# Audio tower on eight cores: more fillers at the start and ahead of the lower solve's products, two gate chunks moved

## The chip, the cores and the metric

The kernel runs on all 8 cores of one Trainium2 chip, one program, each core with its own eighth of the batch. The time is that of the slowest core in device microseconds; lower is better. All data is f32. An f32 matmul stands in the trace as two passes, each a MATMUL row with a weight load (LDWEIGHTS, engine "PEld") of its own.

## What is computed

`reference` is a patch embedding and two layers over 64 sequences of 32 tokens with 256 features. What matters here is the first layer's attention, a gated delta rule with 16 heads of 64:

```python
q = causal_dwconv(x @ Wq, qcw, qcb)      # 4 taps, then silu; k and v likewise
q, k = rope(q), rope(k)                  # and each divided by its length
beta  = sigmoid(x @ bw + bb)
alpha = exp(-exp(A_log) * softplus(x @ gkw + gkb + dt_bias))
def step(S, (qt, kt, vt, at, bt)):       # over the 32 tokens
    ot = qt . S + D * (qt . kt) * vt
    S  = at * (S - bt * kt (kt . S)) + bt * kt vt
g = x @ Wg
o = g * silu(o * rsqrt(mean(o*o) + 1e-6) * onorm_w)
return o @ Wo
```

Ahead of it stand a layernorm and the patch embedding `relu(p @ W1 + b1) @ W2 + b2`; behind it a mixture of 8 experts with the best 2 per token, a state space layer with 16 states, and three matrices in a row with a tanh. Each adds to the residual.

## The kernel before

A core holds its 256 tokens (8 sequences of 32) with the features on the partitions. The kernel is written engine by engine: in each phase every engine has a function that issues its instructions in a fixed order, and semaphores are waited for where data crosses engines. The order below is the order that runs.

**Start (`phase_tokens`).** SyncE issues the transfers one behind the other: four pieces of x and W1 (512 KB each), the vectors, W2, the constants, Wab, then Wkqv (3 MB) and the rest. TensorE first runs fillers, `keep_warm`: matmuls of a tile of zeros (`mem.idle`, 128x256) into a PSUM bank that is overwritten later. They compute nothing that is used. Then the embedding: L194, 8 taps times 2 halves, two taps for each piece of x that has landed; L202; the layernorm's sums with two more groups of fillers; and at L462 the wait for Wkqv ahead of the first projection L409.

**Projections and comparisons (`phase_attention`).** There are HC = 8 chunks of two heads. `project(n)` is k, q and v of a chunk, `convolve_v(n)` (L420) the taps of v. VectorE does the taps and the rotation of k and q and ends each chunk with L760. `compare(n)` (L443) multiplies k and q against k for each sequence and waits for L760; two transposes of v (L452) follow. `GATES_BESIDE` tells behind which comparison the gate matmuls `gate_sums(c)` (L397, x @ Wg for chunk c, 2 matmuls each) stand. They write the banks that the projections used, so they wait until ScalarE has read the last ones (`v_acted`).

**The solve.** The scores go to VectorE, which lays them out by head (L809, L810) and eliminates 32 rows in two halves. The lower half (`solved_low`) ends in the table `low_table` (L889, `low_ready`). The upper one (`solved_high`, two counts for each step: product L334 and subtraction L342) ends in `table` (L896, `table_ready`). TensorE meanwhile does the last gate matmuls, two products of the last layer's weights (L483, L489) and the lengths of q (L430: 16 matmuls of 128x2).

**The products.** TensorE's order is then: `solve_low(0)` (L500, 64 matmuls of 32x64), which waits for `low_ready`; `attend_own(0)` (L510, two matmuls of 128x512); `attend(0, 0)` and `attend(0, 1)` (L500, 32 each), which wait for `table_ready` and for ScalarE's copy of the first products (L683, `low_kept`); `solve_low(1)` (L500, 64), `attend_own(1)`, the turning of the first results `turn(0, 0)` (L529), `attend(1, 0)` and so on, to the projection Wo (L539).

Of the kernel before, what the change touches and what calls it, by code (L numbers as in the profile page):

```python
# [26 lines left out]
HC = INNER // P  # L27
# [11 lines left out]
IDLE = 256  # L39
# [3 lines left out]
def named(nc, ctx, names):  # L43
    return [ctx.enter_context(nc.semaphore(n)) for n in names.split()]
# [113 lines left out]
def phase_tokens(nc, mem, dram, loads):  # L158

    hT, vec, cols = mem.hT, mem.vec, mem.cols  # L160
    x_and_w1 = mem.part([P, TAPS, N + D])
    x, w1 = x_and_w1[:, :, 0:N], x_and_w1[:, :, N:N + D]
    w2 = mem.part([P, KD, D])
    hid = mem.part([P, KD, N])
    with ExitStack() as ctx:
        ps = ctx.enter_context(nc.psum_tensor("ps_tokens", [P, 8, BANK], F32))
        x_in = named(nc, mem.ctx, " ".join(f"x_in_{i}" for i in range(X_PIECES)))
        w2_in, vec_in, idle_set, hid_summed, hid_ready, out_summed = named(
            nc, mem.ctx, "w2_in vec_in idle_set tok_hid_summed tok_hid_ready tok_out_summed")
        block = ctx.enter_context(nc.Block())  # L170
        step = TAPS // X_PIECES

        @block.sync
        def _(sp):
            for i in range(X_PIECES):
                own = slice(i * step, (i + 1) * step)
                sp.dma_start(x_and_w1[:, own], dram["x_and_W1"][:, own]).then_inc(x_in[i], 16)
            sp.dma_start(vec[:], dram["vec"]).then_inc(vec_in, 16)
            sp.dma_start(w2, dram["W2"]).then_inc(w2_in, 16)
            sp.dma_start(mem.const[:], dram["const"]).then_inc(loads.const, 16)  # L180
            for w, name, sem in ((mem.w_ab, "Wab", loads.kqv), (mem.w_kqv, "Wkqv", loads.kqv), (mem.w_g, "Wg", loads.g),
                                 (mem.ffn_wT, "ffn_wT", loads.ffn), (mem.ffn_a1, "ffn_a1", loads.ffn),
                                 (mem.ffn_a2, "ffn_a2", loads.ffn), (mem.w_o, "Wo", loads.o)):
                sp.dma_start(w[:], dram[name]).then_inc(sem, 16)

        @block.tensor
        def _(pe):
            pe.wait_ge(idle_set, 1)
            mem.keep_warm(pe, ps[:, 7, 0:IDLE], 4)
            for p in range(TAPS):  # L190
                if p % step == 0:
                    pe.wait_ge(x_in[p // step], 16)
                for m in range(KD):
                    mm = pe.matmul(ps[:, m, 0:N], w1[:, p, m * P:(m + 1) * P], x[:, p, :],  # L194
                                   start=(p == 0), stop=(p == TAPS - 1))
                    if p == TAPS - 1:
                        mm.then_inc(hid_summed, 1)
            pe.wait_ge(w2_in, 16)
            for k in range(KD):
                pe.wait_ge(hid_ready, k + 1)  # L200
                for m in range(KD):
                    mm = pe.matmul(ps[:, 2 + m, 0:N], w2[:, k, m * P:(m + 1) * P], hid[:, k, :],  # L202
                                   start=(k == 0), stop=(k == KD - 1))
                    if k == KD - 1:
                        mm.then_inc(out_summed, 1)

        @block.scalar
        def _(act):
            act.preload_act_table_set(LOG_AND_EXP)
            act.wait_ge(vec_in, 16)  # L210
            for m in range(KD):
                act.wait_ge(hid_summed, m + 1)
                c = cols["b1"] + m
                act.activation(hid[:, m, :], ps[:, m, 0:N], ACT.Relu, bias=vec[:, c:c + 1]).then_inc(hid_ready, 1)

        @block.vector
        def _(dve):
            dve.memset(mem.idle[:], 0.0).then_inc(idle_set, 1)
            dve.wait_ge(vec_in, 16)
            for m in range(KD):  # L220
                dve.wait_ge(out_summed, m + 1)
                c = cols["b2"] + m
                dve.tensor_scalar(hT[:, m, :], ps[:, 2 + m, 0:N], vec[:, c:c + 1], None,
                                  ALU.add)
# [7 lines left out]
def phase_attention(nc, mem, ps, dram, loads, moe):  # L232
# [46 lines left out]
    with ExitStack() as ctx:  # L279
# [15 lines left out]
        V_BANK, E_BANK, SMALL_BANK = 4, 5, 7  # L295
# [1 line left out]
        LENGTHS = SUBS * 2 * HEADS  # L297
        first = part([P, KD, D], o_at)

        GATES_BESIDE = {HC - 2: range(2), HC: range(2, HC)}  # L300
        O_STEPS = 4
        CONV_TAPS = 2 * (CONV - 1)
        PADS, CLEARED, FIRST_RAWS = 2, 4, 3
# [76 lines left out]
        def _(pe):  # L380
# [8 lines left out]
            def gate_sums(c):  # L389

                if c == 0:
                    pe.wait_ge(loads.g, 16)
                    pe.wait_ge(raw_copied, FIRST_RAWS + HC - 1)
                if c == 2:
                    pe.wait_ge(v_acted, HC)
                for k in range(KD):
                    mm = pe.matmul(ps[:, c // 2, (c % 2) * N:(c % 2 + 1) * N], mem.w_g[:, k, c * P:(c + 1) * P],  # L397
                                   xn[:, k, :], start=(k == 0), stop=(k == KD - 1))
                if c % 2:
                    mm.then_inc(g_summed, 1)  # L400
# [23 lines left out]
            def lengths():  # L424

                pe.wait_ge(q_squared, HC)
                for n in range(HC):
                    for s in range(SUBS):
                        at = LENGTHS + s * HEADS + 2 * n
                        mm = pe.matmul(ps[:, SMALL_BANK, at:at + 2], q_squares[:, n, s * P:(s + 1) * P], cst["pick2"],  # L430
                                       start=True, stop=True)
                mm.then_inc(lengths_summed, 1)
# [34 lines left out]
            for n in range(HC + 1):  # L467
                if n + 2 < HC:
                    project(n + 2)
                if n + 1 < HC:  # L470
                    convolve_v(n + 1)
                if n:
                    compare(n - 1)

                for c in GATES_BESIDE.get(n, ()):
                    gate_sums(c)
# [13 lines left out]
                                   start=(k == 0), stop=(k == KD - 1))  # L490
            mm.then_inc(ffn_summed, 1)
            lengths()

            def of_tokens(s, bank, matrix, values, start, stop, heads=range(HEADS)):

                whole = start and stop
                for h in heads:
                    for j in range(SPB):
                        q = slice(j * L, j * L + L)
                        mm = pe.matmul(ps[q, bank + h // HC, (h % HC) * DH:(h % HC + 1) * DH], matrix[q, s, h, :],  # L500
                                       values[q, s, h * DH:(h + 1) * DH],
                                       start=whole or (start and h % HC == 0),
                                       stop=whole or (stop and h % HC == HC - 1))
                return mm
# [1790 lines left out]
def program(nc, dram, out, cols, cst, n_vec, n_const):  # L2295
    with ExitStack() as ctx:
        mem = Memory(nc, ctx, cols, cst, n_vec, n_const)
        loads = Loads(nc, ctx)
        phase_tokens(nc, mem, dram, loads)
        ps = ctx.enter_context(nc.psum_tensor("ps_layers", [P, 8, BANK], F32))  # L2300

        before, mem.used, mem.limit = mem.limit, 0, mem.words
        moe = Experts(nc, mem, ps, loads)
        behind, mem.used, mem.limit = mem.used, 0, before
        phase_attention(nc, mem, ps, dram, loads, moe)
        mem.used, mem.limit = behind, mem.words
        phase_rest(nc, mem, ps, dram, loads, moe, out)
# [102 lines left out]
```

## Time and profile before

| | |
|---|---|
| runs | 269.08, 282.75, 267.7 us; median 269.08 |
| the profiled execution's own time | 268.54 us |
| its slowest core's span | 266.7 us (core 3); the others 263.4 to 266.6 |
| busy share of the span | TensorE 91%, VectorE 65%, ScalarE 60%, GpSimd 38% |
| mean granted TensorE clock | 0.965 to 0.974 of 2.4 GHz |

The span reaches from a core's first to its last instruction; the time has 1.84 us around it. A busy TensorE is not one at its peak: matmuls overlap, their ends are modelled, and a matmul at 1.2 GHz is as busy as one at 2.4. The page cuts the span into 40 slices of 6.7 us, and its row of granted clocks is

```profile
PEclk9999999999869669999999999999999999999999
```

Digits below 9 stand in the slices between 66 and 100 us: that is the solve. Idle times are written behind a row in square brackets, with what ended them; "issue" means that the engine waited for nothing that the profile shows.

### The profile page before, as it was taken

To read this page: it belongs to the slowest core of one execution; us is meant where nothing else is said; L and a number is where in the kernel's file an instruction comes from. 1 tells how busy PE (TensorE), PEld (TensorE's weight loads), DVE (VectorE), ACT (ScalarE), POOL (GpSimd) and SP (SyncE) were. 2 spreads that over 40 slices of the span, in tenths; PEclk is the share of its full clock that TensorE was granted. 3 is DMA by queue.
4 is the path that set the end of the run, shared out by engine and by line. 5 is a ranking of instruction groups with operands and counts; after the bars stand their busy time and mean duration, and the time that the engine had idled before them with its cause. 6 is when DMAs were issued, how large, how long until landed. Compare 5 with 4: busy or idle time off the path is not lost.

```text
span 266.7 us, 6056 instructions; the slowest of 8 cores (263.4 to 266.7 us)
## 1 busy us (share of the span) xinstructions
PE 243.7 (91%) x2404; PEld 216.0 (81%) x2404; DVE 173.0 (65%) x377; ACT 160.4 (60%) x380; POOL 102.1 (38%) x119
## 2 busy tenths in 40 slices
PE   5898999999598496998999999999999999899994
PEld 3676878887487375788899999999999898789983
DVE  0002789999799964361640873246679898989972
ACT  1012585877435934665454524055599789999994
POOL 0009578820000000002440351130334999999920
PEclk9999999999869669999999999999999999999999
DMA  7999992000760000000996000000260000720001
GB/s 144 361 318 290 362 296 93 4 0 2 189 227 1 0 5 2 5 0 0 233 294 266 2 0 2 0 4 0 64 255 2 0 1 18 95 50 4 0 2 39
DMA packets 7403, 24.22 MB, mean 91 GB/s; under 512 B 896, under 2 KB 2880, under 8 KB 6608
## 3 DMA queue, kind: packets, MB, share of 16 engines
q1 hardware_dynamic: 7376, 23.85, 29.8%
q8 instruction: 19, 0.31, 0.5%
q14 instruction: 8, 0.07, 0.1%
HBM read 23.55 MB, written 0.29 MB: 89 GB/s over the span
## 4 chain that ended last, share of the span: by engine, by line
PE 43%; DVE 6%; ACT 1%; issue 1%; POOL 0%; ACTq 0%; DVEq 0%; POOLq 0%
PE ps_layers L1086 10%; PE ps_layers L1098 9%; PE ps_layers L1072 3%; PE ps_layers L1350 3%; PE ps_layers L1412 3%; PE ps_layers L1323 2%; DVE scratch L1665 2%; PE ps_layers L1056 2%; PE ps_layers L1434 1%; PE ps_layers L1354 1%; PE ps_layers L1410 1%; DVE ps_layers L1607 1%; PE ps_layers L136 1%; PE ps_layers L119 1%; PE ps_layers L1339 1%
## 5 line engine op out<-in xcount | busy, mean ns | idle before, releaser
L1569 ACT ACTIVATE scratch<-scratch 128x124 f32<-128x124 f32 x128 | 39.0, 393 | 3.0 <-DVE scratch L1665 2.2
L1205 POOL TENSOR_TENSOR scratch<-scratch 128x512 f32<-128x512 f32 x16 | 20.0, 1274 | 47.8 <-DVE scratch L1179 44.3
L1665 DVE TENSOR_TENSOR_SCAN scratch<-scratch,ps_layers 128x512 f32<-128x512 f32 x32 | 37.5, 1206 | 1.2 <-PE ps_layers L1410 0.5
L1729 POOL MEMSET scratch<- 128x48 f32 x1 | 0.1, 145 | 69.4 <-POOLq L279 69.4
L739 DVE SCALAR_TENSOR_TENSOR scratch<-scratch,vec 128x256 f32<-128x256 f32 x48 | 21.9, 509 | 3.8 <-ACT scratch L578 2.2
L409 PE MATMUL ps_layers<-scratch 128*128 128x256 f32 x96 | 22.5, 381 | 0.3 <-ACT scratch L606 0.3
L376 POOL TENSOR_SCALAR scratch<-scratch 128x1 f32<-128x1 f32 (+30 forms) x31 | 18.2, 588 | 7.1 <-ACT scratch L640 4.3
L409 PEld LDWEIGHTS ps_layers<-scratch 128*128 128x128 f32 x96 | 17.6, 190 | 3.3 <-ACT scratch L606 0.7
L1179 DVE SCALAR_TENSOR_TENSOR scratch<-scratch,ps_layers 128x512 f32<-128x512 f32 x16 | 10.3, 683 | 15.2 <-ACT scratch L1130 15.2
L1755 POOL TENSOR_TENSOR scratch<-scratch,w_up_early 128x512 f32<-128x512 f32 x16 | 17.3, 1091 | 7.4 <-DVE scratch L1665 7.1
L1755 POOL TENSOR_TENSOR scratch<-scratch,w_down_early 128x512 f32<-128x512 f32 (+1 forms) x16 | 16.2, 1039 | 1.2 <-DVE scratch L1665 0.5
L500 PE MATMUL ps_layers<-scratch 32*32 32x64 f32 x512 | 10.4, 238 | 6.6 <-DVE scratch L889 4.2
L1543 POOL TENSOR_TENSOR scratch<-scratch 128x512 f32<-128x512 f32 x15 | 16.0, 1082 | 0.0
L500 PEld LDWEIGHTS ps_layers<-scratch 32*32 32x32 f32 x512 | 9.3, 121 | 8.3 <-issue 8.3
L1086 PE MATMUL ps_layers<-scratch,w_up_early 128*128 128x128 f32 x128 | 15.8, 277 | 0.0
L1098 PE MATMUL ps_layers<-scratch,w_down_early 128*128 128x128 f32 x128 | 15.8, 276 | 0.0
L1086 PE MATMUL ps_layers<-scratch 128*128 128x128 f32 x128 | 15.8, 276 | 0.0
L1098 PE MATMUL ps_layers<-scratch 128*128 128x128 f32 x128 | 15.4, 275 | 0.0
L420 PE MATMUL ps_layers<-scratch,w_down_early 128*128 128x256 f32 x64 | 15.1, 377 | 0.0
L1086 PEld LDWEIGHTS ps_layers<-scratch,w_up_early 128*128 128x128 f32 x128 | 14.9, 192 | 0.2
L1098 PEld LDWEIGHTS ps_layers<-scratch,w_down_early 128*128 128x128 f32 x128 | 14.9, 192 | 0.2 <-issue 0.2
L1086 PEld LDWEIGHTS ps_layers<-scratch 128*128 128x128 f32 x128 | 14.9, 192 | 0.1
(252 smaller groups left out, 568.0 us busy)
## 6 DMA issues: line engine op xcount, KB each, us to landing
scratch<-in_Wkqv SPq DMA_DIRECT2D x1, 3072.0 KB, 18.0
scratch<-in_x_and_W SPq DMA_DIRECT2D x4, 512.0 KB, 8.3
w_up_early<-in_W_up SPq DMA_DIRECT2D x4, 512.0 KB, 19.9
w_down_early<-in_W_down SPq DMA_DIRECT2D x4, 512.0 KB, 8.3
scratch<-in_W_up SPq DMA_DIRECT2D x4, 512.0 KB, 9.9
scratch<-in_W_down SPq DMA_DIRECT2D x4, 512.0 KB, 12.4
scratch<-in_Wg SPq DMA_DIRECT2D x1, 1024.0 KB, 21.1
scratch<-in_Wo SPq DMA_DIRECT2D x1, 1024.0 KB, 23.3
```

Source lines behind the costliest of these rows:

```text
L376: pool.tensor_scalar(decay[:, t, 0:t], decay[:, t - 1, 0:t], ALPHA[:, t:t + 1], None, ALU.mult).then_inc(decay_step, 1)
L409: mm = pe.matmul(proj_banks(n)[:, kind * N:(kind + 1) * N] if n else first_bank(kind), mem.w_kqv[:, kind, k, n * P:(n + 1) * P], xn[:, k, ...
L420: mm = pe.matmul(proj_banks(n)[:, 3 * N:4 * N], v_taps[:, n, j], padded[n % 2][:, 2 * SEQ:3 * SEQ, j:j + L], start=(j == 0), stop=(j == CO ...
L500: mm = pe.matmul(ps[q, bank + h // HC, (h % HC) * DH:(h % HC + 1) * DH], matrix[q, s, h, :], values[q, s, h * DH:(h + 1) * DH], start=whol ...
L739: dve.scalar_tensor_tensor(own, padded[n % 2][:, kind * SEQ:(kind + 1) * SEQ, j:j + L], tap_weight(kind, n, j), own, ALU.mult, ALU.add).th ...
L1086: mm = pe.matmul(self.ps[:, self.UP[e % 2], m * P:(m + 1) * P], w_up[:, k, m * P:(m + 1) * P], self.norm.xn[i][:, k, :], start=(k == 0), s ...
L1098: mm = pe.matmul(self.ps[:, self.DOWN, c * P:(c + 1) * P], w_down[:, m, c * P:(c + 1) * P], self.acts[e % 2][:, m, :], start=(e == 0 and m ...
L1205: pool.tensor_tensor(self.gated[s % GATED], self.gated[s % GATED], self.shares_sb[i][:, e:e + 1].broadcast_to([P, FC, P]), ALU.mult).then_ ...
L1543: pool.tensor_tensor(self.scaled[s % SCALED], self.du_of_token[s // STATES], self.b_column(s).broadcast_to([P, IC * P]), ALU.mult).then_in ...
L1569: a = act.activation(out[:, c, :, 1:L], self.delta[i].rearrange("p c (q l) -> p c q l", l=L)[:, c, :, 1:L], ACT.Exp, scale=self.neg_a[:, w ...
L1665: dve.tensor_tensor_scan(state, self.factor[s % FACTORS].rearrange("p a b -> p (a b)"), self.input_bank(s), 0.0, ALU.mult, ALU.add).then_i ...
L1755: return engine.tensor_tensor(self.weighed[s % Y_BUFFERS][:, first:behind], self.state[s % STATE_BUFFERS][:, first:behind], self.rows[i][: ...
```

## The change

Three edits, all on TensorE. The fillers at the start go from 4 to 7 matmuls. Six fillers are put ahead of `solve_low(0)`, into PSUM bank 5, behind a wait for the tenth count of the upper solve. The gate matmuls of chunks 2 and 3 go from behind the last comparison to behind the one before, and wait for one `v_acted` less; those of chunks 4 to 7 stay.

```diff
             pe.wait_ge(idle_set, 1)
-            mem.keep_warm(pe, ps[:, 7, 0:IDLE], 4)
+            mem.keep_warm(pe, ps[:, 7, 0:IDLE], 7)
...
-        GATES_BESIDE = {HC - 2: range(2), HC: range(2, HC)}
+        GATES_BESIDE = {HC - 2: range(2), HC - 1: range(2, 4), HC: range(4, HC)}
...
                 if c == 2:
+                    pe.wait_ge(v_acted, HC - 1)
+                if c == 4:
                     pe.wait_ge(v_acted, HC)
...
             lengths()
+            pe.wait_ge(solved_high, 10)
+            mem.keep_warm(pe, ps[:, E_BANK, 0:IDLE], 6)
```

TensorE's row before, from the comparison of chunk 6 to the lengths of q (a row is a run of equal matmuls; L443 is a comparison, L452 its transposes, L397 gate matmuls; the changed file is 2 to 4 lines longer, so there they are L445, L454 and L399):

```order
L397 MATMUL ps_layers<-scratch 128x256 x4
L443 MATMUL ps_layers<-scratch 32x64 x16
L452 MATMUL ps_layers<-const,scratch 128x128 x2
L443 MATMUL ps_layers<-scratch 32x64 x16
L452 MATMUL ps_layers<-const,scratch 128x128 x2
L397 MATMUL ps_layers<-scratch 128x256 x12
```

And in the changed kernel:

```order
L399 MATMUL ps_layers<-scratch 128x256 x4
L445 MATMUL ps_layers<-scratch 32x64 x16
L454 MATMUL ps_layers<-const,scratch 128x128 x2
L399 MATMUL ps_layers<-scratch 128x256 x4
L445 MATMUL ps_layers<-scratch 32x64 x16
L454 MATMUL ps_layers<-const,scratch 128x128 x2
L399 MATMUL ps_layers<-scratch 128x256 x8
```

Four of the twelve gate matmuls moved ahead of the last comparison. The second place is TensorE's row from the lengths of q into the products, in the changed kernel (L432 are the lengths, L83 the fillers, L504 the products L500 of before, L514 is L510):

```order
L432 MATMUL ps_layers<-const,w_in 128x2 [waits q_squared]
L432 MATMUL ps_layers<-const,w_in 128x2 x15
L83 MATMUL ps_layers<-idle 128x256 [waits solved_high]
L83 MATMUL ps_layers<-idle 128x256 x5
L504 MATMUL ps_layers<-scratch 32x64 [waits low_ready,q_kept,ffn_whole_ready]
L504 MATMUL ps_layers<-scratch 32x64 x63
L514 MATMUL ps_layers<-scratch,const 128x512 [waits own_ready,g_kept]
L514 MATMUL ps_layers<-scratch,const 128x512
L504 MATMUL ps_layers<-scratch 32x64 [waits low_kept,table_ready]
```

Before, the lengths were followed directly by the products' wait; the six fillers with a wait of their own are new, and all that stands behind keeps its order.

## Rows read from the trace of the kernel before

**Rows 1.** Cores: span, mean granted clock.

```profile
core 2: 265.3 us, clock 0.974
core 3: 266.7 us, clock 0.966
core 4: 264.8 us, clock 0.965
```

**Rows 2.** TensorE's timeline, core 3: start us, us, instructions [idle <-releaser].

```profile
7.45 10.02 PE L194 MATMUL ps_tokens<-scratch 128*128 128x256 f32 x32 [2.48 <-DMA scratch<-in_x_and_W]
...
26.09 2.84 PE L409 MATMUL ps_layers<-scratch 128*128 128x256 f32 x12
```

**Rows 3.** The same of core 4.

```profile
6.34 7.32 PE L194 MATMUL ps_tokens<-scratch 128*128 128x256 f32 x32 [1.72 <-DMA scratch<-in_x_and_W]
...
22.83 2.87 PE L409 MATMUL ps_layers<-scratch 128*128 128x256 f32 x12 [0.57 <-DMA scratch<-in_Wkqv]
```

**Rows 4.** The same of core 2.

```profile
25.21 2.87 PE L409 MATMUL ps_layers<-scratch 128*128 128x256 f32 x12 [1.74 <-DMA scratch<-in_Wkqv]
```

**Rows 5.** TensorE's timeline, core 3, solve and products.

```profile
66.85 1.90 PE L397 MATMUL ps_layers<-scratch 128*128 128x256 f32 x8
69.49 0.46 PE L443 MATMUL ps_layers<-scratch 64*32 64x64 f32 x32 [0.74 <-DVE scratch L760]
...
72.32 0.68 PE L443 MATMUL ps_layers<-scratch 64*32 64x64 f32 x32 [2.00 <-DVE scratch L760]
...
73.41 7.67 PE L397 MATMUL ps_layers<-scratch 128*128 128x256 f32 x24
...
93.59 3.64 PE L500 MATMUL ps_layers<-scratch 32*32 32x64 f32 x128 [4.17 <-DVE scratch L889]
97.24 2.61 PE L510 MATMUL ps_layers<-scratch,const 128*128 128x512 f32 x4
99.78 2.00 PE L500 MATMUL ps_layers<-scratch 32*32 32x64 f32 x122
102.27 1.99 PE L500 MATMUL ps_layers<-scratch 32*32 32x64 f32 x128 [0.49 <-issue]
106.00 0.31 PE L500 MATMUL ps_layers<-scratch 32*32 32x64 f32 x6 [1.74 <-issue]
```

**Rows 6.** VectorE's timeline, core 3, the solve.

```profile
86.60 0.29 DVE L342 TENSOR_TENSOR scratch<-scratch 128x130 f32<-128x130 f32 x1
...
92.40 1.04 DVE L889 STREAM_TRANSPOSE scratch<-scratch 128x512 f32<-128x512 f32 x1
...
97.24 1.07 DVE L896 STREAM_TRANSPOSE scratch<-scratch 128x512 f32<-128x512 f32 x1
```

**Rows 7.** ScalarE's timeline, core 3: the copies of the products.

```profile
97.28 1.03 ACT L683 ACTIVATE scratch<-ps_layers 128x1024 f32<-128x1024 f32 x1 [2.95 <-PE ps_layers L500]
...
106.35 1.03 ACT L683 ACTIVATE scratch<-ps_layers 128x1024 f32<-128x1024 f32 x1 [0.65 <-PE ps_layers L500]
```

**Rows 8.** Windows, core 3: us, PE, PEld, DVE, ACT, POOL busy, PEclk, DMA, GB/s.

```profile
94.40:94.50 0.10, 0.10 (x16) 0.10 (x11) 0.10 (x1) 0.00 (x0) 0.00 (x0) 0.50 0.78 164
99.40:99.50 0.10, 0.10 (x2) 0.00 (x0) 0.00 (x0) 0.00 (x0) 0.00 (x0) 1.00 0.85 164
103.30:103.40 0.10, 0.10 (x23) 0.10 (x15) 0.10 (x1) 0.00 (x0) 0.00 (x0) 1.00 0.78 164
108.40:108.50 0.10, 0.10 (x3) 0.02 (x1) 0.00 (x0) 0.00 (x0) 0.00 (x0) 1.00 0.89 164
```

**Rows 9.** The page's DMA queues: packets, MB, share.

```profile
q8 instruction: 19, 0.31, 0.5%
```

**Rows 10.** TensorE's timeline, core 4, the products.

```profile
90.30 3.64 PE L500 MATMUL ps_layers<-scratch 32*32 32x64 f32 x128 [5.81 <-DVE scratch L889]
...
102.44 0.31 PE L500 MATMUL ps_layers<-scratch 32*32 32x64 f32 x6 [1.70 <-issue]
102.68 3.39 PE L510 MATMUL ps_layers<-scratch,const 128*128 128x512 f32 x4
```

## The prediction

> **What bounds the kernel now.** I read the list of cores first. The time counted is the slowest core's: the profiled execution took 268.54 us, of which core 3's span is 266.7, so 1.84 us lie around the span. The cores differ (core 4 has 264.8) [rows 1], though all run the same program. So I asked next where a slow core loses its time, and took the timeline of TensorE for the start. Core 3 runs its first fillers until 4.97, idles 2.48 us for the input, and then needs 10.02 us for L194. Core 4 needs 7.32 us for the same 32 passes [rows 2, 3]. (An f32 matmul is two passes in the trace; a pass of 256 columns comes every 0.21 us at 2.4 GHz and every 0.43 us at 1.2.) The granted clock in the rows is no help this early, the durations are. Everything behind is shifted by that: the first projection L409 starts at 26.09 on core 3, held by its own engine, and at 22.83 or 25.21 on cores 4 and 2, held by the Wkqv transfer [rows 2 to 4]. From L409 to the end of the span core 3 takes 240.6 us and core 2 (span 265.3) 240.1, so the start is nearly the whole spread.
>
> The second place is the delta rule's solve, from 72 to 106 us, again by TensorE's timeline [rows 5]. TensorE waits 2.00 us for VectorE before the last comparison, runs it in 0.68 us where the one before took 0.46, so it is at 1.2 GHz, and needs 7.67 us for 24 passes that take 5.1 at full clock [rows 5]. None of this is on the path: it ends far before the lower solve's products, which wait 4.17 us more for VectorE's L889. The granted clock is down there as well (0.50 in 94.4:94.5 [rows 8]). The products L500 take 3.64 us where 128 such passes take 1.99 at full clock, and L510 takes 2.61 [rows 5].
>
> What comes after is the reading that decides. The attention products behind L510 need two things: the kept sums (L683, ready 97.28 + 1.03 = 98.31) and VectorE's transposed table (L896, also 98.31) [rows 6, 7]. TensorE itself is free at about 99.8. Then L500 stops twice with "issue" as the reason, 0.49 and 1.74 us, and exactly 128 matmuls, each with its weight load, lie between the two restarts [rows 5]. Each stop goes with a 0.1 us burst at 164 GB/s, 16 KB, on the otherwise silent DMA; the page lists 19 such packets on the instruction queue [rows 8, 9]. So instructions come in blocks of 256, and in this stretch TensorE eats a block (2.0 us) faster than the next arrives: the burst at 103.3 follows the restart at 102.27 by 1.0, and the next restart, 106.00, follows it by 3.73. The block before it was asked for when the wait for L683 and L896 ended at 98.31, and could run 3.96 us later. The burst at 108.4 comes 1.0 us after the second L683 ends (106.35 + 1.03 = 107.38) [rows 7, 8], though TensorE had entered that block at 106.00. So a wait near a block's head, here 28 instructions in (6 products and 4 passes each of L510 and L529, all with their weight loads), holds back the request for the next block. Core 4 agrees: its products start at 90.30 and restart at 102.44, 12.14 us later; core 3's restart comes 12.41 us after 93.59, though the two cores' clocks differ in between [rows 5, 10]. What I call the block's position is counted from these restarts: a boundary lies right at the first product L500, the next one right at L510.
>
> **The change, part by part.** *Three more fillers at the start.* At 1.2 GHz they add 3 x 0.85 = 2.6 us, so TensorE is busy to at most 7.5 instead of 4.97, where core 3's input arrives at 7.45 [rows 2]. Cover: the input wait. On a core whose input comes earlier (6.34 on core 4 [rows 3]) it may cost up to about 1 us, which the wait for Wkqv hides there (its L409 waits for the transfer). If the clock is up when L194 starts, core 3 gets back 10.02 - 7.32 = 2.7 us of TensorE time, but the Wkqv transfer then is the late one. Where it lands on core 3 no row shows; between 22.8 and 26.09, and the latest that another core waited for is 25.21 [rows 4]. I take that one, since the slowest of eight counts: 26.09 - 25.21 = **-0.9**. Ends: 0, if the transfer is as late as TensorE was, and -2.7.
>
> *Gate matmuls of chunks 2 and 3 moved.* Eight passes, 1.90 us at full clock [rows 5], go into the 2.00 us that TensorE waits for VectorE. At full clock they end about 0.4 us before the comparison. In exchange the engine does not idle there, so the last comparison should run at full clock: 0.46 instead of 0.68 us, **-0.2** on the path through VectorE's solve. The 1.7 us taken from behind the comparison are worth nothing, since 4.17 us of idle lie there. Ends: -0.2; or +1.2, if the clock is already down: 8 x 0.43 = 3.4 us from about 70.2 (behind the comparison of 69.49 and its transposes) end 1.2 past 72.32.
>
> *Six fillers ahead of the products.* They wait for the upper solve's tenth count, the end of VectorE's L342 at 86.60 + 0.29 = 86.89 [rows 6]. The products can start at 92.40 + 1.04, so there are 6.6 us. Twelve passes take 2.6 us at full and 5.1 us at half clock, to 92.0; they delay nothing. Queued behind them on TensorE is only the products' own wait. They issue no DMA and write a PSUM bank that is rewritten next. With them the products may run at full clock: 3.64 becomes 1.99, and L510 2.61 becomes 1.99. By TensorE's chain alone this is 2.3 us, but VectorE's table at 98.31 stands in the way: the attention products could start at about 98.4 instead of 99.78, 1.4 us. And even that would be lost in the block waits, if the blocks stayed where they are: the request goes out when the table is ready, before and after, and the restart stays at 12.4 us behind the start of the products.
>
> But the blocks move. The nine new matmuls are 36 instructions (two passes each, with their weight loads), so each boundary falls 36 earlier in the work. The boundary that lay at the first product now lies inside L430, with the fillers' wait 12 and the products' wait 36 instructions behind it. The next lies 36 instructions before the end of the first products, and the table's wait 44 behind it. If the request goes out before 36 instructions are issued (I know only that it is later than 28), the fillers' release at 86.9 asks for the block of the products and the products themselves for the one after. Then, counted from the products' start T0: products to 2.0, L510 to 4.0, attention from 4.8 (table), at the next boundary 6.4; its request goes out there, it runs 3.7 later at 10.1, and 18 matmuls remain: done at 10.4. Before, the restart at 12.4 had 6 matmuls left: 12.7. That is -2.3. With the clock still at 1.2 GHz: products to 3.6, L510 to 6.2, boundary at 7.85, block at 11.55, done at 11.85: -0.85. If the request goes out only after more than 44 instructions, TensorE stops inside the products for the block asked for at T0 and again behind the table: +0.4, or +0.7 at the low clock. Whether a core has the higher clock at T0 depends on the moment: the fillers end 1.5 us before T0 at the low clock and 4 us before at the full one, and in the second case the clock may fall again. As the slowest of eight cores counts, I stay near the low-clock end: **-1.1**. Ends: -2.3 and +0.7.
>
> **Sum.** 268.54 - 0.9 - 0.2 - 1.1 = **266.3 us**. The profiled execution is 0.5 below the median of the three runs, 269.08, so against that median it is 1.0% less.
>
> **The rivals.** (a) *Everything lands*: all late cores have the full clock at T0. 268.54 - 0.9 - 0.2 - 2.3 = 265.1. For: all cores have the same idle to fill. Against: eight cores must agree. 15%. (b) *The block request stays late* (after 36 instructions or more): the products stop for their own block, and the stage gives between nothing and a loss of 0.4: 267.4 to 267.9. For: the trace bounds the request only from below. 20%. (c) *The change does not do what it says at the start*: L409 of the slowest core waits for Wkqv whatever the clock. 268.54 - 0.2 - 1.1 = 267.2. For: six cores wait for that transfer already. 10%. (d) *Gate matmuls at the low clock hold the last comparison*: 266.3 + 0.2 + 1.2 = 267.7. 5%. (e) *Slower*: the products finish early, TensorE idles longer for the table and the block, and the clock falls in L510 of the second half. Core 4 shows the price: L510 takes 3.39 instead of 1.99, and with the turns behind it core 4 needs 264.8 - 22.83 = 242.0 from L409 on where core 2 needs 240.1, so 1.9 [rows 1, 3, 10]. It decides if it hits a core whose start is late and the blocks give nothing: 268.54 - 0.9 - 0.2 + 1.9 = 269.3. Against: core 3 idles 2.2 us there before, and was not hit. 10%. (f) *The blocks have no part in it*: the stops of 0.49 and 1.74 us have another cause that goes along with TensorE's own start, and only the clock counts. Then the stage gains what the table leaves, 99.78 - 98.4 = 1.4: 268.54 - 0.9 - 0.2 - 1.4 = 266.0. Against: the burst one us behind each restart [rows 8]. 5%. The Trainium skill's page "Runtime: NRT & Kernel Launch", section "Instruction fetch mechanics", leads there too: it says that instructions are refilled in 16 KiB blocks of 256 and that crossing a boundary is mostly hidden. By that rule the trace agrees on the size, and its 1.74 us speak against the hiding [rows 5]. The forecast has the rest, 35%.
>
> **How the numbers follow.** The range takes in (f), (c), (d), (b) and (a), with half a us below (a) for a start that gains more, and reaches up to just short of (e): 264.6 to 269.2. About 2% of 269, some 5 us, is what separates a difference from none. Faster by over 2% (below 263.7) needs (a) and the larger end of the start: 4%. Slower by over 2% (above 274.5) needs costs that no case has: 2%. Within: 94%.
>
> **What would show it.** In the changed kernel: L194 of every core at about 7.3 us plus its input waits, and L409 everywhere held by the Wkqv transfer; the last comparison at 0.46 us; the clock at 1.00 when the first products start, and these at 2.0 us. For the blocks: a 16 KB burst at about 88 us, one during the products and not after the table, a single long "issue" stop, in the second solve's products with 18 matmuls left, and some 10.1 us instead of 12.4 from the products' start to that restart. If the burst still follows the start of the products and TensorE stops inside them, (b) holds. If the restart comes at 12.4 as before, the whole reading of the blocks is wrong.

## The result: slower by 5%, and the profile after

The changed kernel took 281.8 us in the median (281.3 to 282.9 in six executions). The kernel before took 267.7, 269.1, 282.8 and 283.7 us in that series. The kernel before, too, has executions in which two to six cores run at a lower clock and the time is 277 to 292 us (20 of the 63 that ran beside the experiments; I call them disturbed), and in the changed kernel all six are like that, with four or six cores at 0.88: this is the effect itself. Against the two undisturbed times it is 1.051 times the time, 95% interval 1.038 to 1.065; against the mean of all 63 executions of before, 273.4 us, it is 3% more. The forecast was 266.3, its range 264.6 to 269.2.

The list of cores of the changed kernel shows where to look first (its profiled execution took 281.3 us):

```profile
core 0: 278.6 us, clock 0.881
core 1: 279.0 us, clock 0.880
core 2: 279.4 us, clock 0.881
core 3: 279.2 us, clock 0.877
core 4: 262.3 us, clock 0.985
core 5: 261.0 us, clock 0.986
core 6: 277.5 us, clock 0.880
core 7: 278.2 us, clock 0.881
```

Six cores have a mean clock of 0.88, and two have 0.985 and spans of 261 and 262, which is less than any core had before [rows 1]. The page's row of granted clocks, of core 2, tells when:

```profile
PEclk9988888888888668888888888999999999999998
```

A slice is 7.0 us here. The row shows 8 from the third slice to the twenty-fifth, 14 to 175 us, with two slices of 6 at the solve; before it showed 9 but for the solve. Windows on core 2 put the fall and the rise closer (the columns are those of [rows 8]):

```profile
8.00:11.00 3.00, 3.00 (x16) 2.64 (x15) 0.00 (x0) 0.00 (x0) 0.00 (x0) 1.00 1.03 322
...
12.70:15.00 2.30, 2.30 (x10) 1.66 (x8) 0.00 (x0) 0.31 (x1) 0.00 (x0) 0.81 1.19 369
...
110.00:170.00 60.00, 58.80 (x570) 55.23 (x570) 25.92 (x67) 28.24 (x44) 13.94 (x16) 0.81 0.29 89
180.00:270.00 90.00, 88.23 (x755) 82.22 (x753) 70.45 (x108) 71.07 (x191) 58.41 (x55) 1.00 0.16 37
```

The clock is 1.00, falls to 0.81 in the middle of the embedding (at 11.6 to 12.8 us on the six cores) and stays there until 173 to 175 us, but for stretches of 0.50 in and behind the solve. This is neither of the two levels that the prediction reckoned with. TensorE's timeline of the start, first core 2 and then core 4 (start us, us, instructions [idle <-releaser]):

```profile
1.19 5.12 PE L83 MATMUL ps_tokens<-idle 128*128 128x256 f32 x14 [1.19 <-DVE idle L218]
7.52 7.60 PE L194 MATMUL ps_tokens<-scratch 128*128 128x256 f32 x32 [1.21 <-DMA scratch<-in_x_and_W]
...
25.02 3.44 PE L411 MATMUL ps_layers<-scratch 128*128 128x256 f32 x12 [0.27 <-DMA scratch<-in_Wkqv]
```

```profile
24.59 2.87 PE L411 MATMUL ps_layers<-scratch 128*128 128x256 f32 x12 [1.71 <-DMA scratch<-in_Wkqv]
```

On these two cores L194 is fast, as forecast (7.6 us on core 2, where core 3 needed 10.02 before [rows 2]), and L411 (L409 before) is held by the transfer. On core 6 it is held too, by 0.22 us; on the other five no row shows such a wait. But the first projection takes 3.44 us on core 2 and 2.87 on core 4, and so it goes on: from there to the end core 2 needs 279.4 - 25.02 = 254.4 us, core 4 262.3 - 24.59 = 237.7. The lower clock costs the core some 16.7 us. Core 4, which it spares, needs 2.4 us less than the best core before (240.1), and its timeline of the solve and the products shows from where:

```profile
70.83 0.46 PE L445 MATMUL ps_layers<-scratch 64*32 64x64 f32 x32 [0.26 <-DVE scratch L764]
...
85.27 5.34 PE L83 MATMUL ps_layers<-idle 128*128 128x256 f32 x12 [2.27 <-DVE scratch L342]
91.91 1.99 PE L504 MATMUL ps_layers<-scratch 32*32 32x64 f32 x128 [1.29 <-DVE scratch L893]
93.82 1.99 PE L514 MATMUL ps_layers<-scratch,const 128*128 128x512 f32 x4
96.65 3.47 PE L504 MATMUL ps_layers<-scratch 32*32 32x64 f32 x232 [0.84 <-DVE scratch L900]
101.45 0.54 PE L504 MATMUL ps_layers<-scratch 32*32 32x64 f32 x24 [1.33 <-issue]
```

The products run at full clock, there is one long stop, and the restart is 9.54 us behind T0, the start of the products; before it was 12.14 to 12.41 [rows 5, 10]. Windows on core 4 show the 16 KB bursts of instructions:

```profile
80.50:80.60 0.10, 0.10 (x3) 0.10 (x2) 0.07 (x2) 0.10 (x2) 0.00 (x0) 1.00 0.60 164
88.00:88.10 0.10, 0.10 (x2) 0.10 (x1) 0.07 (x2) 0.10 (x2) 0.00 (x0) 0.50 0.00 0
94.50:94.60 0.10, 0.10 (x2) 0.05 (x1) 0.10 (x1) 0.10 (x1) 0.00 (x0) 1.00 0.59 164
98.70:98.80 0.10, 0.10 (x24) 0.10 (x16) 0.10 (x1) 0.06 (x1) 0.00 (x0) 1.00 0.76 164
```

One comes at 80.5, none at 88, and then two behind T0, at 94.5 and 98.7. So there are two questions: what brings the 0.81, and whether clock or blocks make the 2.4 us.

### The profile page after: what moved, and what is told of

It reads as the page before. It is cut to its first block, busy times and chain, and to the rows that moved or that the text cites. A ratio compares the mean times of both kernels' runs of the same rounds, so it can differ in the third digit from the quotient of the medians.

```text
span 279.4 us, 6092 instructions; the slowest of 8 cores (261.0 to 279.4 us)
## 1 busy us (share of the span) xinstructions
PE 265.1 (95%) x2422; PEld 234.5 (84%) x2422; DVE 171.9 (62%) x377; ACT 160.0 (57%) x380; POOL 100.6 (36%) x119
## 4 chain that ended last, share of the span: by engine, by line
PE 45%; DVE 5%; ACT 1%; issue 1%; POOL 0%; ACTq 0%; DVEq 0%; POOLq 0%
PE ps_layers L1090 11%; PE ps_layers L1102 10%; PE ps_layers L1076 3%; PE ps_layers L1354 3%; PE ps_layers L1416 2%; PE ps_layers L1327 2%; DVE scratch L1669 2%; PE ps_layers L1060 2%; PE ps_layers L1438 1%; PE ps_layers L1358 1%; PE ps_layers L1414 1%; DVE ps_layers L1611 1%; PE ps_layers L136 1%; PE ps_layers L1040 1%; PE ps_layers L119 1%
## 5 line engine op out<-in xcount | busy, mean ns | idle before, releaser
L743 DVE SCALAR_TENSOR_TENSOR scratch<-scratch,vec 128x256 f32<-128x256 f32 x48 | 21.0, 487 | 11.1 <-ACT scratch L595 7.9
L411 PE MATMUL ps_layers<-scratch 128*128 128x256 f32 x96 | 26.8, 439 | 0.3 <-DMA scratch<-in_Wkqv 0.3
L411 PEld LDWEIGHTS ps_layers<-scratch 128*128 128x128 f32 x96 | 20.8, 222 | 4.1 <-DMA scratch<-in_Wkqv 0.7
L376 POOL TENSOR_SCALAR scratch<-scratch 128x1 f32<-128x1 f32 (+30 forms) x31 | 16.9, 544 | 9.6 <-ACT scratch L644 6.8
L422 PE MATMUL ps_layers<-scratch,w_down_early 128*128 128x256 f32 x64 | 18.2, 436 | 0.0
L1090 PE MATMUL ps_layers<-scratch,w_up_early 128*128 128x128 f32 x128 | 17.2, 293 | 0.0
L1102 PE MATMUL ps_layers<-scratch,w_down_early 128*128 128x128 f32 x128 | 17.2, 293 | 0.0
L1090 PE MATMUL ps_layers<-scratch 128*128 128x128 f32 x128 | 16.9, 289 | 0.0
L1090 PEld LDWEIGHTS ps_layers<-scratch,w_up_early 128*128 128x128 f32 x128 | 16.3, 207 | 0.3
L1102 PEld LDWEIGHTS ps_layers<-scratch,w_down_early 128*128 128x128 f32 x128 | 16.4, 207 | 0.2 <-issue 0.2
L422 PEld LDWEIGHTS ps_layers<-scratch,w_down_early 128*128 128x128 f32 x64 | 14.1, 222 | 2.5
L1102 PE MATMUL ps_layers<-scratch 128*128 128x128 f32 x128 | 16.1, 283 | 0.0
L1090 PEld LDWEIGHTS ps_layers<-scratch 128*128 128x128 f32 x128 | 16.0, 203 | 0.1
L1102 PEld LDWEIGHTS ps_layers<-scratch 128*128 128x128 f32 x128 | 15.6, 200 | 0.0
```

The source lines that it names most:

```text
L376: pool.tensor_scalar(decay[:, t, 0:t], decay[:, t - 1, 0:t], ALPHA[:, t:t + 1], None, ALU.mult).then_inc(decay_step, 1)
L411: mm = pe.matmul(proj_banks(n)[:, kind * N:(kind + 1) * N] if n else first_bank(kind), mem.w_kqv[:, kind, k, n * P:(n + 1) * P], xn[:, k, ...
L422: mm = pe.matmul(proj_banks(n)[:, 3 * N:4 * N], v_taps[:, n, j], padded[n % 2][:, 2 * SEQ:3 * SEQ, j:j + L], start=(j == 0), stop=(j == CO ...
L743: dve.scalar_tensor_tensor(own, padded[n % 2][:, kind * SEQ:(kind + 1) * SEQ, j:j + L], tap_weight(kind, n, j), own, ALU.mult, ALU.add).th ...
L1090: mm = pe.matmul(self.ps[:, self.UP[e % 2], m * P:(m + 1) * P], w_up[:, k, m * P:(m + 1) * P], self.norm.xn[i][:, k, :], start=(k == 0), s ...
L1102: mm = pe.matmul(self.ps[:, self.DOWN, c * P:(c + 1) * P], w_down[:, m, c * P:(c + 1) * P], self.acts[e % 2][:, m, :], start=(e == 0 and m ...
```

## Experiments: what brings the lower clock

The first four kernels ran on one chip. One has only the start edit, the others only the solve's. "Disturbed" is an execution in which at least one core has a mean clock below 0.93.

**Seven fillers, nothing else.**

```diff
-            mem.keep_warm(pe, ps[:, 7, 0:IDLE], 4)
+            mem.keep_warm(pe, ps[:, 7, 0:IDLE], 7)
```

> The kernel before with seven fillers instead of four at the start, nothing else. Theory A (the start sets the state): all eight cores now enter the embedding's matmuls at full clock together, and the granted clock drops to 0.81 at about 12 us on six of eight cores in nearly every execution; the time is then 281 to 283 us as in the changed kernel, and cores that keep the full clock lose the slow start: 262.5 to 265 us. Rival B (the six fillers or the moved gate matmuls in the solve set it): this kernel is as the one before, 267 to 269 us with an occasional execution near 283. Rival C (chance, every kernel falls into this state in half of its executions): half of the executions near 283, half near 267.

281.7 us, ratio 1.053 (1.049 to 1.058), 6 of 6 executions disturbed. Its list of cores:

```profile
core 0: 279.6 us, clock 0.877
core 1: 278.8 us, clock 0.877
core 2: 263.5 us, clock 0.972
core 3: 260.7 us, clock 0.979
core 4: 279.0 us, clock 0.878
core 5: 281.0 us, clock 0.878
```

The fall comes on cores 0 and 1, 4 and 5, at 11.7 to 12.5 us. The three fillers alone bring the whole time, so the theories that put it down to another edit fall. So does chance: with the share of 6 in 20 that the kernel before had beside it, six disturbed executions of six would come up once in some 1400 times, and the changed kernel had six of six as well. One part of the expectation missed: two or four cores fell here, not six. Whether the four or six of the changed kernel come from the solve's edits, the chip or chance is not tested.

**Six fillers ahead of the products, nothing else; the gate move, nothing else; both.**

```diff
             lengths()
+            pe.wait_ge(solved_high, 10)
+            mem.keep_warm(pe, ps[:, E_BANK, 0:IDLE], 6)
```

> The kernel before with the six fillers ahead of the lower solve's products, nothing else (24 instructions more, not 36). Theory A: the start is as before, so the state comes as often as in the kernel before; undisturbed executions gain from the moved instruction blocks and the clock at the products: from the products' start to the restart behind the long issue stop 9.5 to 10.5 us instead of 12.4, the time 265 to 266.5 us. Rival B: 281 to 283 us in every execution. If the blocks had no part in it, the restart stays at 12.4 us and the time at 268.

> The kernel before with the gate matmuls of chunks 2 and 3 moved ahead of the last comparison, nothing else. Both theories: undisturbed executions within 0.4 us of the kernel before, the last comparison at 0.46 us on all cores (a gain of 0.2 us on those that ran it at 0.68). Theory A: the low state as often as in the kernel before. Rival B: it could come in every execution, 281 to 283 us.

> The changed kernel with the four fillers of before at the start: both edits in the solve, not the one at the start. Theory A: the state as often as in the kernel before, undisturbed executions at 265 to 266.3 us (the stage gains 2.2 to 2.4 us as on cores 4 and 5 of the changed kernel's trace, the comparison 0.2). Rival B: 281 to 283 us in every execution. Rival C: half of the executions near 281.

The fillers alone: 265.95 us, ratio 0.992 (0.989 to 0.995), 2 of 7 disturbed. The gates alone: undisturbed executions at 267.4 to 269.8 us, ratio 1.001 (0.999 to 1.004), and 6 of 13 disturbed. Both: 266.16 us, ratio 0.993 (0.990 to 0.996), 1 of 8 disturbed. The medians here are those of all executions, the ratios those of the undisturbed ones. The gate move is worth nothing that can be measured; the fillers give 2 us. The kernel before had 6 of 20 disturbed on this chip.

**All edits, but L194 multiplies zeros instead of x.** The output is then not the reference's.

```diff
-                    mm = pe.matmul(ps[:, m, 0:N], w1[:, p, m * P:(m + 1) * P], x[:, p, :],
+                    mm = pe.matmul(ps[:, m, 0:N], w1[:, p, m * P:(m + 1) * P], mem.idle[:, 0:N],
```

> All edits of the change, seven fillers at the start, but the first product of the embedding, L194, multiplies W1 with the tile of zeros instead of x: same shapes, waits and order, and the data behind it is no longer the reference's (every token gets the same embedding). It asks whether the fall of the granted clock to 0.81 at about 12 us hangs on the operands or on TensorE being busy. Theory D (what the data does in the arrays counts): no core falls to 0.81 in L194; spans 260 to 264 us and a time of about 265.5 us in most executions; or the fall comes later, at the first dense products of real data (L409, from about 23 us). Rival E (busy at full clock on all cores at once is enough): pairs of cores at 0.81 from 11.6 to 12.8 us as with x, and 281 to 283 us in every execution.

264.6 us (263.8 to 265.1), and 0 of 4 executions disturbed, on a chip on which the kernel before had 8 of 14. Windows on core 0:

```profile
8.00:11.00 3.00, 3.00 (x15) 2.40 (x14) 0.00 (x0) 0.00 (x0) 0.00 (x0) 1.00 1.04 370
13.00:15.00 2.00, 1.71 (x8) 1.23 (x7) 0.00 (x0) 0.84 (x2) 0.00 (x0) 1.00 0.98 332
26.00:60.00 34.00, 33.74 (x278) 27.86 (x277) 32.18 (x78) 24.62 (x56) 18.44 (x32) 1.00 0.42 143
```

TensorE and the DMA are about as busy as in the changed kernel, and at as high a clock, but it does not fall, in L194 or in the projections behind. So rival E is out: it is not the engine being busy alone, what it multiplies counts. Two limits: seven fillers with the real x did not run on this chip, and here every token behind L194 has the same data too, so it stays open whether the values in L194 or those behind it keep the clock up. The page "TensorE: Matmul & The Clock Gate" of the Trainium skill, Part 1, has a rule that fits: a peak-current limit takes the die to 13/16 of the clock (0.81) once a third core of that die runs dense matmuls, and zeroed inputs run unthrottled. The level and the zeros agree. Two things do not: here pairs of cores fall and not a die, and core 4 of the changed kernel keeps 1.00 from 26 to 60 and from 110 to 170 us, with TensorE busy for 58.8 of the last 60:

```profile
110.00:170.00 60.00, 58.77 (x544) 56.46 (x543) 26.12 (x67) 25.74 (x41) 16.45 (x18) 1.00 0.30 89
```

**The number of fillers at the start: five, none, two, and four once more.** All have both edits of the solve; the rows that do not are named.

```diff
-            mem.keep_warm(pe, ps[:, 7, 0:IDLE], 4)
+            mem.keep_warm(pe, ps[:, 7, 0:IDLE], 2)
```

> The change with five fillers at the start in place of seven (before: four). Both edits of the solve stay. The version with four took 266.2 us and had the 0.81 clock in 1 of 8 executions, the one with seven had it in 6 of 6. Theory: what counts is how many cores have the full clock when L194 starts, so five give a share in between, about half of the executions at 281 to 283 us, the others at 265 to 266 us. Rival (a threshold between four and five, any core warm enough is enough): every execution at 281 to 283 us. Rival (threshold above five): 265 to 266 us in nearly all, and up to 0.9 us less than with four.

> The change without any filler at the start (before: four, change: seven). Both edits of the solve stay. Theory (the more cores run L194 on x at full clock at once, the likelier the fall to 0.81): fewer than 1 in 8 executions with a pair of cores at 0.88 mean clock, where four fillers had 1 of 8 on a quiet chip and before had 14 of 34. L194 takes about 10 us on most cores and L409 starts up to 1 us later on some: 266 to 267.5 us. Rival (the fall has nothing to do with the fillers below five): as often as before, a fifth to a half of the executions at 281 us or more. Rival (the clock at the start costs more than thought): 268 us or more, all executions alike.

> The change with two fillers at the start in place of seven. Theory: between none and four: at most 1 in 8 executions with a pair of cores at 0.88, the others 265.5 to 267 us. Rival: a fifth to a half of them at 281 us or more, as before on the last chip.

> The change with four fillers at the start, so only its two edits of the solve, once more, beside the versions with none and two on one chip: 265.3 to 267 us in the executions in which all cores keep a mean clock above 0.96, and more executions at 281 us than with none or two, if the theory of the start holds.

| fillers at the start | disturbed executions | undisturbed times, us |
|---|---|---|
| 0 | 0 of 12 | 267.6 to 269.0 |
| 2 | 0 of 12 | 264.6 to 267.7 |
| 4 (twice) | 2 of 14 | 265.3 to 267.3 |
| 4, without one or both edits of the solve | 35 of 97 | |
| 5 | 7 of 10 | 264.6 to 265.7 |
| 7, of real data behind | 12 of 12 | none |
| 7, of zeros behind | 0 of 4 | 263.8 to 265.1 |

(Seven: the changed kernel and the one with only its start edit. The row of 97 is the kernel before and four versions with its start.) The ends of the row are clear. Seven had 12 of 12. None and two had 0 of 24, where the kernels with four that ran beside them on one chip had 11 of 45; with that share 24 in a row come up once in some 800 times. The steps between are not: five ran where the kernel before had 8 of 14, so its 7 of 10 may be the chip's, and against the 2 of 14 of four fillers with both edits the 0 of 24 can be chance. Nor is it excluded that the solve's edits lower the share. A threshold at which every execution falls does not lie at five, which had three undisturbed ones. What differs in the trace is when the clocks rise. With seven every core has 1.00 between 4.1 and 7.4 us, before or just as L194 starts. With two it comes at 8.9 to 13.0, each core at another moment of L194. With four it is mixed: on most cores at 4.2 to 6.7 us, on others at 9.7 to 12.7. But a core's own moment does not decide whether it falls: in the changed kernel the two spared cores rose at 4.3 and 5.0 us, the six others at 4.1 to 7.0.

Five executions of the versions with four or five fillers took 297 to 300 us, with two to four cores at a mean of 0.80 to 0.85. None was profiled.

**Two fillers are the version that beats both kernels**: 265.8 us, ratio 0.990 (0.987 to 0.993), and none of 12 executions disturbed. Undisturbed executions with four fillers are as fast; what two fillers add is the missing risk. From its list of cores:

```profile
core 1: 263.1 us, clock 0.983
core 2: 262.5 us, clock 0.987
...
core 6: 263.4 us, clock 0.985
```

## Experiments: clock or instruction blocks

I measure with two intervals, both free of the start: from T0 to the last long restart, and from L409 to the end of the span (each core's span less its L409 start; the median of eight cores).

**The blocks moved, but TensorE not warmed**: the six fillers 2 columns wide.

```diff
-            mem.keep_warm(pe, ps[:, E_BANK, 0:IDLE], 6)
+            for _ in range(6):
+                pe.matmul(ps[:, E_BANK, 0:2], mem.idle[:, 0:P], mem.idle[:, 0:2], start=True, stop=True)
```

> The six fillers ahead of the lower solve's products stay, with their wait, but each is 2 columns wide instead of 256 (weights and instruction count as before, 24 instructions). Start and gates as before. So the instruction blocks stand exactly as with the six wide fillers, while TensorE does 12 passes of about 0.13 us (the rate of the lengths L430) instead of 12 of 0.2 to 0.43 us. Theory (block position is a cost of its own): the long issue stop comes with 18 passes left, as with the wide fillers, and from the products' start T0 to that restart it takes about 9.9 us at full clock at T0 and about 11.5 us at 1.2 GHz, in place of 12.1 to 12.4; time 265.5 to 267.7 us. Rival (only the clock counts): products at 3.64 us, restart 12.1 us behind T0, time 268.5 us, no change. Should the products take 2.0 us here too, the narrow matmuls keep the clock as well as the wide ones do.

TensorE's timeline, core 0:

```profile
84.70 1.48 PE L495 MATMUL ps_layers<-idle 128*128 128x2 f32 x12
90.43 3.38 PE L503 MATMUL ps_layers<-scratch 32*32 32x64 f32 x128 [4.25 <-DVE scratch L892]
...
95.65 3.57 PE L503 MATMUL ps_layers<-scratch 32*32 32x64 f32 x238
100.62 0.49 PE L503 MATMUL ps_layers<-scratch 32*32 32x64 f32 x18 [1.39 <-issue]
```

The products are as slow as before (3.38 us), and yet there is one long stop with 18 passes left, 10.19 us behind T0 (9.9 to 11.6 on the eight cores). From L409 to the end it takes 239.1 us; with the gates alone, blocks and clock as before, 240.3. Three of its four executions were disturbed, and the undisturbed one took 268.3 us, beyond the 267.7 that the theory allowed. Core 1 set it with a late start, L409 at 26.53; the spans are 261.4 to 266.5. By the interval from L409 the blocks alone are worth about 1.2 us.

**Warmed, but the blocks not moved.** The first attempt went wrong: the kernel that ran under the next expectation was not the one it describes. It had no gate matmul left out, but 58 matmuls of 2 columns ahead of the fillers' wait, to move the blocks by a whole block.

> Six wide fillers ahead of the products, and six of the twelve gate matmuls behind the last comparison left out (for chunks 2 to 7 only the second half of x @ Wg is computed), 24 instructions fewer ahead of 24 more. Start and gate order as before. So TensorE is kept busy ahead of the products, and the instruction blocks stand in the products where they stood before the change. Theory (blocks): two stops behind the table's wait, the long one with 6 passes left, 12.1 to 12.4 us behind T0 although the products take 2.0 us; time 268 to 268.6 us. Rival (only the clock counts): attention starts at T0 + 4.8 and ends its first 128 passes without a long stop, restart or its place at about T0 + 10.9 or earlier; time 266.0 to 267.1 us.

So its 291.7 us are no answer to that text. The 116 narrow passes took 23.06 us on core 0, most of them at a granted clock of 0.50 (from 87.7 to 111.6 us), and T0 came some 21 us late. The products then ran at full clock with all tables ready, and still stopped twice (core 0):

```profile
116.68 2.00 PE L504 MATMUL ps_layers<-scratch 32*32 32x64 f32 x122
119.88 1.99 PE L504 MATMUL ps_layers<-scratch 32*32 32x64 f32 x128 [1.20 <-issue]
123.61 0.31 PE L504 MATMUL ps_layers<-scratch 32*32 32x64 f32 x6 [1.74 <-issue]
```

These are the places of [rows 5] to the pass: a full turn of 256 instructions brings the stops back. Then the six wide fillers ran with six of the twelve gate matmuls left out, and nothing added ahead of them: of x @ Wg only the first half is computed for chunks 2 to 7, so the output is not the reference's.

```diff
-                for k in range(KD):
+                for k in range(KD if c < 2 else 1):
```

> Six wide fillers ahead of the products, and six of the twelve gate matmuls behind the last comparison left out (of x @ Wg only the first half is computed for chunks 2 to 7): 24 instructions fewer ahead of 24 more. Start and gate order as before. TensorE is kept busy ahead of the products, and the instruction blocks stand in them where they stood before the change. Theory (blocks): two stops, the long one with 6 passes left, 11.9 to 12.4 us behind T0 although the products take 1.8 to 2.0 us on most cores; from L409 to the end of the span 240.3 us in the median core, as with the gate move alone; time 267.5 to 268.6 us. Rival (only the clock counts): that stop's place is reached at T0 + 10.9 or earlier, from L409 to the end at most 239.2 us, time 266.0 to 267.1 us.

Undisturbed 267.5 to 270.0 us, ratio 1.001 (0.997 to 1.004), 4 of 10 disturbed. TensorE's timeline, core 2:

```profile
91.44 3.06 PE L502 MATMUL ps_layers<-scratch 32*32 32x64 f32 x128 [2.08 <-DVE scratch L891]
95.13 3.75 PE L512 MATMUL ps_layers<-scratch,const 128*128 128x512 f32 x4 [0.64 <-issue]
98.82 3.84 PE L502 MATMUL ps_layers<-scratch 32*32 32x64 f32 x250
104.06 0.31 PE L502 MATMUL ps_layers<-scratch 32*32 32x64 f32 x6 [1.41 <-issue]
```

The restart with 6 passes left is there, 12.62 us behind T0 (10.8 to 12.6 on the eight cores), and from L409 to the end it takes 239.9 us. Warming alone gives 0.4 here. It is a weak witness for a warm stretch, since only three cores had the products in 1.99 us and five in 3.06 to 3.36. The row of L512 shows what becomes of the gain: it stops on all eight cores, for 0.3 to 1.9 us, and goes on at T0 + 3.4 to 4.1. Before, only cores 1 and 2 had such a stop at L510, of 0.36 and 0.21 us. Products that run faster come to the next block before it is there.

**None at the start**, above, is the third witness. Its net shift is only 24 - 16 = 8 instructions. The products ran at full clock on all eight cores, and it gained nothing: 268.5 us, ratio 1.000 (0.998 to 1.002), 240.3 us from L409 to the end. I had expected 266 to 267.5. Core 1:

```profile
91.49 1.94 PE L503 MATMUL ps_layers<-scratch 32*32 32x64 f32 x123 [1.32 <-DVE scratch L892]
95.04 0.30 PE L503 MATMUL ps_layers<-scratch 32*32 32x64 f32 x5 [1.61 <-issue]
...
99.84 1.99 PE L503 MATMUL ps_layers<-scratch 32*32 32x64 f32 x128 [0.75 <-issue]
103.29 0.41 PE L503 MATMUL ps_layers<-scratch 32*32 32x64 f32 x10 [1.47 <-issue]
```

TensorE stops inside the products for its own block: this is rival (b) of the prediction, at a shift of 8. By shift, the intervals from L409 to the end are:

| shift, instructions | fillers ahead of the products | from L409 to the end, us |
|---|---|---|
| 0 (gates alone) | none | 240.3 |
| 0 | wide | 239.9 |
| 8 (none at the start) | wide | 240.3 |
| 16 (two) | wide | 238.0 |
| 24 (four) | narrow | 239.1 |
| 24 (four) | wide | 238.6; with the gate move 238.0 and 238.3 |
| 28 (five) | wide | 238.0 |
| 36 (seven, zeros behind) | wide | 237.7 |

The step lies between 8 and 16. It is also where the block's burst changes its place: at a shift of 8 it comes 0.8 to 1.4 us behind T0 on seven of eight cores (the eighth, core 6, had its burst at 87.1 and did not stop in the products), at 16 and more it comes 6 to 11 us ahead of T0.

## Why the prediction was wrong, step by step

**Three more fillers at the start, -0.9.** This step failed. What it said of TensorE came, what it said of Wkqv in part: L194 was faster, L411 waited for the transfer on three of eight cores. The latest L411 among cores was 25.02 us, for 26.09 before, near the 25.21 taken. But it took the clock to be 1.2 or 2.4 GHz and a warm start to be free. All rivals rested on these two levels, so none had the third. The true term, with 0.81 from 12 to 174 us, is about +13 us (281.7 against 268.4, the start alone) to +16 us (281.8 against 266.1 with both edits of the solve and four fillers). The forecast gave 2% to anything slower by over 2%, because no case had such a cost. The table of before could have raised the question: one of the three times shown was 282.75 against 269, and I read it as none of the change's business. A lower clock that strikes one execution in three is a risk that an edit can raise. The prediction also called the start nearly the whole spread of the cores; but core 6, at 266.6 us the second slowest, had its L409 at 24.73 and needed 241.9 us from there, as core 4 needed 242.0.

**Gate matmuls, -0.2.** The last comparison took 0.46 us, as said (0.50 on the cores at 0.81). It was worth nothing: 1.001 (0.999 to 1.004) alone. Only cores 0, 3 and 4 had run it at 0.68 before.

**Fillers and blocks, -1.1.** The mechanism stood, the term was mis-sized: from L409 to the end the versions with wide fillers, a shift of 16 to 36 and no fall gained 1.7 to 2.6 us against the 240.3 of the gates alone, near the stated end of 2.3. I stayed near the low-clock end for the sake of the slowest core, but most cores have the full clock at T0, and at the low clock the blocks alone still bring 1.2. By the table, at the start and gates of before, the clock alone gives 0.4, the blocks alone 1.2 and both together 1.7: they add, as far as this interval tells. What a faster run of the products is worth depends on their block, though: at a shift of 8 it was worth nothing. Rival (f) fell with the blocks moved and no warming, and with the warmed kernel without shift, rival (b) holds at a shift of 8 and not at 36.

Inside that step three readings missed. The passes left at the stop are 24, not 18: I forgot the 6 that were left before (and called passes matmuls). The burst forecast at about 88 came at 80.5, ahead of the fillers' release at 85.27, so the fillers' wait does not hold the request. Why pairs, why it lasts to 174 us though the work behind can run at 1.00 on other cores, and whether the disturbed executions of before fall at the same place (none was profiled) is not. The sum without the fall would have been near 265: five fillers gave 264.6 to 265.7 in their three undisturbed executions.

## What to carry to other kernels

Filling idle time to raise the clock can cost more than it gives when all cores then start their real work at full clock together; here none or two fillers at the start were safe and seven were not. Count the disturbed executions of each variant as a result of its own, since a median over undisturbed ones hides a risk of one in three. Where an engine eats small instructions faster than they arrive, a few instructions more or fewer far ahead move the stops, so try shifts of 8 to 36 before judging any other edit there. An edit that gains in a kernel can lose it again through another edit's instruction count, as the missing fillers at the start did.

## What the runs showed of the hardware

- A granted clock of 0.81 that comes in pairs of cores (0 and 1, 2 and 3, and so on), at 11.6 to 12.8 us, and holds for some 160 us; 0.88 in the mean and some 16 us a core.
- It depends on the operands: with seven fillers 12 of 12 executions with x, 0 of 4 with zeros in L194.
- A pass of 2 columns with a weight load of 128x128 took 0.12 us at full clock (12 in 1.48 us) and 0.20 us at a granted 0.50 (25 in 5 us). A long run of them did not keep the clock up: it fell to 0.50 at 87.7 us, 2 us into the 116, and rose at 111.6, 3 us into the wide fillers behind them.
- Stops for instructions, of 0.5 to 1.7 us, return at the same passes when 256 instructions are added ahead of them.
